# Two decoder layers on one core: bulk loads behind the stacking transfers, rows in two pairs, all keys projected first

## The chip, the cores and the metric

The kernel runs on one core of a Trainium2 chip. The metric is the device time of one execution in microseconds (us). The profile calls the engines PE (TensorE), DVE (VectorE), ACT (ScalarE), POOL (GpSimd) and SP (SyncE); PEld is TensorE's loading of weights.

## The reference

512 rows of 128 features pass through four stages, each added to the rows: attention over a graph, an expert layer with one expert of eight, a second graph attention, and an expert layer with two of eight. Before each stage the rows are normalised (mean and variance over the 128 features). The change touches the first stage alone:

```python
msg = h_neigh[None, :, :] + E[edge_types]           # 512 neighbours, 128 features
q = (h_target @ Wq.T + bq).reshape(Bt, H, DH)       # H = 8 heads of DH = 16
k = (msg @ Wk.T + bk).reshape(Bt, Bn, H, DH)
v = (msg @ Wv.T + bv).reshape(Bt, Bn, H, DH)
scores = einsum('bhd,bnhd->bhn', q, k) / sqrt(DH)   # masked where adjacency is 0, softmax over n
out = einsum('bhn,bnhd->bhd', attn, v) @ Wo.T + bo
```

## The kernel before, in words

Each engine runs its own list of instructions, written out by hand, and waits on semaphores; there is no planner. All loads are issued by SyncE (function from line 358) in the order of the program: x, the early weights in four pieces, the four adjacency tiles (line 371), a block of ones (374), bias rows (375), the first two weight chunks (377), and then the stacking transfers.

**Stacking.** fp32 accuracy is reached by splitting a projection into a high and a low part. ScalarE evicts the high part of a projection from PSUM (`project_hi`, L555), VectorE the low part (`low_part`, L878). The first pair of heads is projected directly in the stacked form ("k0", "k1", "q0a", "q0b"), the others once as a whole ("k", "q"); their rows are then copied inside SBUF by DMA into `k_st` and `q_st` (`stack_keys_hi`, `stack_keys_lo`, `stack_queries_hi`, `stack_queries_lo`, all issued through L325). SyncE copies keys of heads 2, 3 and 7 and most queries, GpSimd the keys of heads 4, 5 and 6, ScalarE one piece of head 3 and the high queries of pair 1. Each stacking call first waits for the projection's high or low part. `PROJ` (line 74) gives each projection its PSUM bank, and its order is the order in which the parts are counted on the semaphores `pr_mm`, `pr_hi`, `pr_lo`.

**Units.** A unit is the scores of one tile of 128 rows with one head, used for the row maximum: TensorE computes it (`score_a`, by the name `ps<-k_st,q_st` on L1258), VectorE adds the mask and takes the maximum (`row_max`, L890). There are 32, by halves of the rows (two tiles) and pairs of heads; `a_unit` (line 294) numbers them: units 0 to 3 are pair 0, units 4 to 7 pair 1, 8 to 11 pair 2, 12 to 15 pair 3 of the first half. TensorE works in the order written, with `score_b` (the transposed scores for the exponentials), `mask_back` (turning of the masks, L1294, the second time after unit 9) and `values` between the units.

**GpSimd.** It clears buffers, takes the powers of the row norms (`power`, L439), makes the mask of each adjacency tile (`mask_tile`, L482), issues its stacking copies, makes masks 2 and 3, adds the bias to the values (L498), and then splits weight chunks into high and low parts (`split`, L447, L450, L451): chunks 0 to 7, then small weights (L504 to L516, the last `wg_st`), then the power "ln2a" for the first half's second norm, then chunks 8 to 15 and the power "ln2b". A chunk is 256 KB; chunks are loaded in pairs with one semaphore for two, so a split of chunk 4 waits for chunk 5 too. SyncE loads chunks 2 and 3, a large block of late weights and chunks 4 to 12 behind its last stacking copy (lines 393 to 400).

**Rows at the start.** VectorE takes the statistics of all four tiles of x, then variances and the base of the power (`statistics` L839, `variances` L848 and L851), adds the edge vector to the neighbours (`msgT`, L872), and scales the four tiles (`scaled`, L858) once GpSimd's power is there.

Of the kernel before, what the change touches and what calls it, by code (L numbers as in the profile page):

```python
# [5 lines left out]
F32 = mybir.dt.float32  # L6
# [10 lines left out]
T = N // P  # L17
D = 128
# [47 lines left out]
POWERS = [("ln1", T), ("ln2a", 2), ("ln2b", 2), ("f0", 1), ("f1", 1), ("f2", 1), ("f3", 1),  # L66
# [7 lines left out]
PROJ = {"k0": 2, "k1": 3, "q0a": 7, "k": 6, "q": 2, "q0b": 4}  # L74
# [27 lines left out]
def build(nc, x, adj, early, late, rows, ones, bd, chunks, out):  # L102
# [16 lines left out]
    with ExitStack() as ctx:  # L119
# [174 lines left out]
        def a_unit(n):  # L294

            k, i = divmod(n, 4)
            hf, p = divmod(k, PAIRS)
            if k == 0:
                return hf, p, i // 2, i % 2
            return hf, p, 2 * hf + i % 2, i // 2  # L300
# [35 lines left out]
        def stack_keys_hi(eng, h, blocks=(0, 2)):  # L336

            eng.wait_ge(S["pr_hi"], PROJ_NO["k"] + 1)
            for b in blocks:
                stack(eng, key_rows(h, b), proj_hi[h * DH:(h + 1) * DH, 0, :], keys_stacked(h))  # L340
# [17 lines left out]
        def _(sp):  # L358
# [11 lines left out]
            for t in range(1, T):  # L370
                sp.dma_start(adj_sb[:, t, :], adj_t[t]).then_inc(ld_adj[t], 16)
            b = slice(3 * BLOCK, 4 * BLOCK)
            staged_ones = big[b, H:2 * H - 4, :]
            sp.dma_start(staged_ones, ones.rearrange("p (h n) -> p h n", h=H - 4)).then_inc(S["ld_ones"], 16)
            sp.dma_start(rows_sb[:, :], rows.partition_broadcast(P)).then_inc(S["ld_rows"], 16)
            for c in range(FRONT_CHUNKS):
                load_chunk(sp, c)

            sp.wait_ge(S["zeroed_k"], 1)
            stack_keys_hi(sp, 2)  # L380
            stack_keys_lo(sp, 2)
            stack_queries_lo(sp, 1)
            stack_keys_hi(sp, 3, (2,))
            stack_keys_lo(sp, 3)
            stack_queries_hi(sp, 2)
            stack_queries_lo(sp, 2)
# [30 lines left out]
        def _(pool):  # L417
# [5 lines left out]
            nc.gpsimd.memset(f_sb[:, :, D + 1:D + 2], 0.0)  # L423
            nc.gpsimd.memset(gate[:, :, :], 0.0)
            nc.gpsimd.memset(wT_st[:, :].bitcast(F32), 0.0).then_inc(S["zeroed"], 1)
# [50 lines left out]
            power("ln1")  # L476
# [9 lines left out]
            mask_tile(1)  # L486
            pool.wait_ge(S["zeroed_k"], 1)
# [59 lines left out]
        def _(act):  # L547
# [92 lines left out]
            project_hi("k1", k_st[:, 1, :], e_("bk0", 1, 2))  # L640
            project_hi("q0a", q_st[:, 0, half_cols(0)], e_("bq0"), half_cols(0))
            turned(1)
            project_hi("k", proj_hi[:, 0, :], e_("bk"))
# [179 lines left out]
        def _(dve):  # L823
# [44 lines left out]
            statistics(x_sb, range(T))  # L868
            variances(range(T), "ln1")

            dve.wait_ge(S["ld_keys"], 16)
            nc.vector.tensor_scalar(msgT[:, :], e_("hnT"), e_("e1"), None, ALU.add).then_inc(S["msg_made"], 1)  # L872
            scaled(x_sb, xn, range(T), "ln1", S["ln1"])
# [70 lines left out]
            for a in range(2):  # L944
                low_part(f"k{a}", second, k_st[second, a, :], k_st[second, a, :], e_("bk0", a, 2)[second, :])
            low_part("q0a", third, q_st[third, 0, half_cols(0)], q_st[third, 0, half_cols(0)], e_("bq0")[third, :],
                     half_cols(0))
            low_part("k", every, proj_lo[:, 0, :], proj_hi[:, 0, :], e_("bk"))
# [307 lines left out]
        def _(pe):  # L1256
# [18 lines left out]
            def values(i):  # L1275

                pe.wait_ge(S["ld_wv"], 16)
                pe.wait_ge(S["pr_lo"], PROJ_NO["k1" if i == 0 else "q0a"] + 1)
                for t in (2 * i, 2 * i + 1):
                    to = ps[:, V_BANKS[i], (t % 2) * 2 * P:(t % 2 + 1) * 2 * P]  # L1280
                    last = mm(to, msgT[:, tok(t)], e_("wv"))
                last.then_inc(S["v_mm"], 1)
# [16 lines left out]
            def score_a(n):  # L1299

                hf, p, t, a = a_unit(n)
                if p == 0:
                    pe.wait_ge(S["pr_lo"], PROJ_NO["q0b" if hf else "q0a"] + 1)
# [114 lines left out]
            project("k1", e_("wk0", 1, 2), msgT)  # L1418
# [3 lines left out]
            pe.wait_ge(S["ld_all"], 16)  # L1422
            project("k", e_("wk"), msgT)
# [483 lines left out]
```

## Time and profile before

| | |
|---|---|
| median of 3 runs | 158.14 us (158.0 to 159.84) |
| the profiled execution | 157.13 us |
| its span, first to last instruction | 155.3 us |
| busy, TensorE / weight loads | 146.4 us (94%) / 109.3 us (70%) |
| busy, VectorE / ScalarE / GpSimd | 117.4 / 95.4 / 85.4 us |
| granted TensorE clock | 0.999 of full speed |

Instructions on an engine are shown with start and length; the engine's idle time before one stands in square brackets, with what ended it. For a DMA issue the length is the time the issuing queue spends on it, and the time to landing is a number of its own. A busy TensorE is not one at its peak, since the ends of pipelined matmuls are modelled.

### The profile page before, as it was taken

What the parts mean: (1) busy time and instruction counts of PE and PEld (TensorE: products, weight loads), DVE (VectorE), ACT (ScalarE), POOL (GpSimd) and SP (SyncE); (2) the same over time, 40 slices, a digit from 0 to 9 for tenths busy, and PEclk for the clock granted to TensorE, in tenths of its full rate; (3) what the DMA queues carried; (4) which work ended last, traced back from release to release, by engine and by line L of the source; (5) the groups of instructions that cost most, each with busy time, mean ns of one, the idle gap of its engine ahead of it and who ended that gap; (6) DMA issues with size and microseconds to landing.
All of it is one profiled execution on the core that took longest, in us unless ns stands there. A gap on an engine that the chain in (4) does not pass through costs nothing.

```text
span 155.3 us, 2671 instructions
## 1 busy us (share of the span) xinstructions
PE 146.4 (94%) x854; PEld 109.3 (70%) x854; DVE 117.4 (76%) x339; ACT 95.4 (61%) x187; POOL 85.4 (55%) x120
## 2 busy tenths in 40 slices
PE   7898899899999999998999999879999999999991
PEld 2256576456686678786878988567888888888890
DVE  3779799666664289399959962946998999998973
ACT  3267668355789967069444367319894966876900
POOL 8879999979996999999547070310000033213030
PEclk9999999999999999999999999999999999999999
DMA  4997658998001984000000000000000000000002
GB/s 175 326 279 181 154 110 321 326 226 285 25 0 19 319 241 171 0 0 0 6 0 0 0 0 4 0 0 0 0 2 4 2 0 0 0 0 0 4 0 68
DMA packets 6925, 12.61 MB, mean 81 GB/s; under 512 B 1088, under 2 KB 1984, under 8 KB 6848
## 3 DMA queue, kind: packets, MB, share of 16 engines
q1 hardware_dynamic: 6224, 11.86, 25.4%
q0 software_dynamic: 288, 0.30, 0.9%
q10 hardware_dynamic: 400, 0.30, 0.7%
q8 instruction: 7, 0.11, 0.3%
q14 instruction: 6, 0.05, 0.1%
HBM read 10.22 MB, written 0.26 MB: 67 GB/s over the span
## 4 chain that ended last, share of the span: by engine, by line
PE 63%; POOL 11%; DVE 11%; ACT 5%; DMA 4%; issue 4%; POOLq 1%; DVEq 0%; ACTq 0%
PE ps L1258 59%; POOL w_lo L451 2%; DMA q_st<-h_lo 2%; POOL w_lo L450 2%; DMA x_sb<-in_x 2%; DVE xn L858 2%; POOL w_hi L447 2%; POOL root L439 2%; DVE stats L839 2%; POOL k_st L450 1%; ACT big L793 1%; PE ps L1324 1%; ACT part L612 1%; POOL k_st L451 1%; DVE w_hi L1164 1%
## 5 line engine op out<-in xcount | busy, mean ns | idle before, releaser
L473 POOL TENSOR_TENSOR o_sb<-o_sb,part 128x512 f32<-128x512 f32 x5 | 6.9, 1382 | 40.4 <-DVE part L1205 34.3
L890 DVE CUSTOM_DVE_ANT_0 ps<-ps,mask 128x512 f32<-128x512 f32 x32 | 22.0, 704 | 5.6 <-PE ps L1258 5.4
L793 ACT ACTIVATE big<-ps,early_sb 128x512 f32<-128x512 f32 x32 | 20.8, 684 | 8.4 <-PE ps L1258 8.3
L591 ACT ACTIVATE big<-ps 128x1024 f32<-128x1024 f32 x16 | 16.4, 1027 | 6.0 <-PE ps L1258 5.7
L1258 PE MATMUL ps<-q_st,k_st 128*128 128x256 f32 x64 | 18.3, 374 | 0.0
L1258 PE MATMUL ps<-k_st,q_st 96*128 96x512 f32 x32 | 13.9, 456 | 1.2 <-DVE mx L890 0.9
L1258 PE MATMUL ps<-maskT,identb 128*128 128x512 bf16 (+3 forms) x42 | 15.0, 357 | 0.0
L1258 PE MATMUL ps<-w_hi,h_hi 128*128 128x512 f32 (+1 forms) x36 | 14.1, 392 | 0.0
L1164 DVE TENSOR_TENSOR h_lo<-big,h_hi 128x512 fp32r<-128x512 f32 x16 | 12.6, 811 | 1.3 <-ACT h_hi L801 1.0
L1258 PE MATMUL ps<-w_lo,h_hi 128*128 128x512 f32 (+1 forms) x36 | 13.2, 368 | 0.0
L1258 PEld LDWEIGHTS ps<-q_st,k_st 128*128 128x128 f32 x64 | 12.5, 195 | 0.8
L1164 DVE TENSOR_TENSOR w_hi<-big,w_hi 128x512 fp32r<-128x512 f32 x16 | 12.4, 810 | 0.5 <-ACT w_hi L801 0.3
L439 POOL TENSOR_TENSOR root<-base,minus_half 128x1 f32<-128x1 f32 (+2 forms) x10 | 6.5, 659 | 9.9 <-DVE base L851 9.9
L1037 DVE SCALAR_TENSOR_TENSOR x<-ps,gate,x 128x128 f32<-128x128 f32 x32 | 11.2, 350 | 1.0
L1258 PE MATMUL ps<-w_hi,h_lo 128*128 128x512 f32 (+1 forms) x36 | 11.9, 371 | 0.0
L450 POOL TENSOR_TENSOR w_lo<-w_raw,w_hi 128x256 fp32r<-128x256 f32 x12 | 8.8, 736 | 1.0
L451 POOL TENSOR_TENSOR w_lo<-w_raw,w_hi 128x256 fp32r<-128x256 f32 x12 | 9.2, 763 | 0.0
L1258 PE MATMUL ps<-big,v_sb 128*32 128x256 f32 x128 | 8.6, 385 | 0.4 <-ACT maskT L569 0.4
L1258 PEld LDWEIGHTS ps<-k_st,q_st 96*128 96x128 f32 x32 | 5.8, 188 | 4.3 <-issue 1.5
L447 POOL TENSOR_SCALAR w_hi<-w_raw 128x512 fp32r<-128x512 f32 x12 | 7.6, 631 | 0.8 <-DMA w_raw<-in_chunks 0.8
L482 POOL TENSOR_SCALAR mask<-adj_sb 128x512 bf16<-128x512 int32 x4 | 7.7, 1929 | 0.3
L1258 PEld LDWEIGHTS ps<-maskT,identb 128*128 128x128 bf16 x42 | 4.1, 99 | 5.2 <-issue 3.1
(261 smaller groups left out, 401.9 us busy)
## 6 DMA issues: line engine op xcount, KB each, us to landing
w_raw<-in_chunks SPq DMA_DIRECT2D x12, 256.0 KB, 6.9
adj_sb<-in_adj SPq DMA_DIRECT2D x4, 256.0 KB, 4.6
k_raw<-in_chunks SPq DMA_DIRECT2D x4, 256.0 KB, 3.5
big<-in_chunks SPq DMA_DIRECT2D x4, 256.0 KB, 3.4
late_sb<-in_late SPq DMA_DIRECT2D x1, 988.5 KB, 7.4
sel<-late_sb SPq DMA_DIRECT2D x1, 512.0 KB, 10.4
q_raw<-in_chunks SPq DMA_DIRECT2D x2, 256.0 KB, 4.8
early_sb<-in_early SPq DMA_DIRECT2D x1, 387.0 KB, 3.3
```

The lines of the kernel that those rows point to most:

```text
L439: nc.gpsimd.tensor_tensor(root[:, a:b], base[:, a:b], minus_half[:, 0:b - a], ALU.pow)\
L447: then(nc.gpsimd.tensor_scalar(hi, raw, 1.0, 0.0, ALU.mult, ALU.add))
L450: nc.gpsimd.tensor_tensor(lo[:, half_cols(0)], raw[:, half_cols(0)], hi[:, half_cols(0)], ALU.subtract)
L451: nc.gpsimd.tensor_tensor(lo[:, half_cols(1)], raw[:, half_cols(1)], hi[:, half_cols(1)], ALU.subtract)\
L473: nc.gpsimd.tensor_tensor(acc[:, :], acc[:, :], part[:, e % 2, :], ALU.add).then_inc(S["acc_made"], 1)
L482: nc.gpsimd.tensor_scalar(mask[:, t, :], adj_sb[:, t, :], 0.0, MASKED, ALU.is_equal, ALU.mult)\
L591: nc.scalar.activation(big[:, 2 * h:2 * h + 2, :], ps[:, b:b + 2, :], ACT.Exp, scale=DH ** -0.5)\
L793: nc.scalar.activation(whole[:, c, :], ps[:, (c + 1) % 4, :], ACT.Gelu, bias=e_("fb1", i, E * KT)).then_inc(S["h_act"], 1)
L890: nc.vector.tensor_tensor_reduce(out=ps[:, n % 2, :], in0=ps[:, n % 2, :], in1=mask[:, t, :], scale=1.0, scalar=-3e38, op0=ALU.add, op1=AL ...
L1037: return nc.vector.scalar_tensor_tensor(out=x2[:, t, :], in0=ps[:, bank, i * D:(i + 1) * D], scalar=gate[:, t, e:e + 1], in1=(x1 if e == 0 ...
L1164: nc.vector.tensor_tensor(low[:, c, :], whole[:, c, :], high[:, c, :], ALU.subtract)\
L1258: return nc.tensor.matmul(out_, lhsT, rhs, start=start, stop=stop, skip_group_check=True)
```

## The change

The order of the projections becomes k0, k, q0a, k1, q, q0b (before k0, k1, q0a, k, q, q0b) on TensorE, ScalarE and VectorE, and their counts follow. The first norm is made in two pairs of tiles with a power each, and the message add stands between the statistics of the two pairs. SyncE issues adjacency tiles 2 and 3 behind the first three key copies, the ones behind the copies of head 3, and the bias rows and chunks 0 and 1 behind the queries of pair 2. Two of GpSimd's memsets (`gate`, `wT_st`) move behind the first two masks. Units 0 to 3 are numbered by head first, so that units 1 and 3 use tile 1.

```diff
-POWERS = [("ln1", T), ("ln2a", 2), ...
+POWERS = [("ln1a", 2), ("ln1b", 2), ("ln2a", 2), ...
-PROJ = {"k0": 2, "k1": 3, "q0a": 7, "k": 6, "q": 2, "q0b": 4}
+PROJ = {"k0": 2, "k": 6, "q0a": 7, "k1": 3, "q": 2, "q0b": 4}
...
             hf, p = divmod(k, PAIRS)
-            if k == 0:
-                return hf, p, i // 2, i % 2
             return hf, p, 2 * hf + i % 2, i // 2
...
-            for t in range(1, T):
+            def load_adj(t):
                 sp.dma_start(adj_sb[:, t, :], adj_t[t]).then_inc(ld_adj[t], 16)
+
+            load_adj(1)
             b = slice(3 * BLOCK, 4 * BLOCK)
             staged_ones = big[b, H:2 * H - 4, :]
+            sp.wait_ge(S["zeroed_k"], 1)
+            stack_keys_hi(sp, 2)
+            stack_keys_lo(sp, 2)
+            load_adj(2)
+            load_adj(3)
+            stack_queries_lo(sp, 1)
+            stack_keys_hi(sp, 3, (2,))
+            stack_keys_lo(sp, 3)
             sp.dma_start(staged_ones, ones.rearrange("p (h n) -> p h n", h=H - 4)).then_inc(S["ld_ones"], 16)
+            stack_queries_hi(sp, 2)
+            stack_queries_lo(sp, 2)
             sp.dma_start(rows_sb[:, :], rows.partition_broadcast(P)).then_inc(S["ld_rows"], 16)
             for c in range(FRONT_CHUNKS):
                 load_chunk(sp, c)
-
-            sp.wait_ge(S["zeroed_k"], 1)
-            stack_keys_hi(sp, 2)
-            stack_keys_lo(sp, 2)
-            stack_queries_lo(sp, 1)
-            stack_keys_hi(sp, 3, (2,))
-            stack_keys_lo(sp, 3)
-            stack_queries_hi(sp, 2)
-            stack_queries_lo(sp, 2)
             sp.wait_ge(S["ld_ones"], 16)
...
-            nc.gpsimd.memset(f_sb[:, :, D + 1:D + 2], 0.0)
-            nc.gpsimd.memset(gate[:, :, :], 0.0)
-            nc.gpsimd.memset(wT_st[:, :].bitcast(F32), 0.0).then_inc(S["zeroed"], 1)
+            nc.gpsimd.memset(f_sb[:, :, D + 1:D + 2], 0.0).then_inc(S["zeroed"], 1)
...
             pool.wait_ge(S["zeroed"], 1)
-            power("ln1")
+            power("ln1a")
+            power("ln1b")
...
             mask_tile(0)
             mask_tile(1)
+            nc.gpsimd.memset(gate[:, :, :], 0.0)
+            nc.gpsimd.memset(wT_st[:, :].bitcast(F32), 0.0).then_inc(S["zeroed"], 1)
...
-            project_hi("k1", k_st[:, 1, :], e_("bk0", 1, 2))
+            project_hi("k", proj_hi[:, 0, :], e_("bk"))
             project_hi("q0a", q_st[:, 0, half_cols(0)], e_("bq0"), half_cols(0))
             turned(1)
-            project_hi("k", proj_hi[:, 0, :], e_("bk"))
+            project_hi("k1", k_st[:, 1, :], e_("bk0", 1, 2))
...
-            statistics(x_sb, range(T))
-            variances(range(T), "ln1")
-
+            statistics(x_sb, [0, 1])
+            variances([0, 1], "ln1a")
             dve.wait_ge(S["ld_keys"], 16)
             nc.vector.tensor_scalar(msgT[:, :], e_("hnT"), e_("e1"), None, ALU.add).then_inc(S["msg_made"], 1)
-            scaled(x_sb, xn, range(T), "ln1", S["ln1"])
+            statistics(x_sb, [2, 3])
+            variances([2, 3], "ln1b")
+            scaled(x_sb, xn, [0, 1], "ln1a", S["ln1"])
+            scaled(x_sb, xn, [2, 3], "ln1b", S["ln1"])
...
-            for a in range(2):
+            def first_keys_low(a):
                 low_part(f"k{a}", second, k_st[second, a, :], k_st[second, a, :], e_("bk0", a, 2)[second, :])
+
+            first_keys_low(0)
+            low_part("k", every, proj_lo[:, 0, :], proj_hi[:, 0, :], e_("bk"))
             low_part("q0a", third, ...)
-            low_part("k", every, proj_lo[:, 0, :], proj_hi[:, 0, :], e_("bk"))
+            first_keys_low(1)
             row_max(0)
...
-                pe.wait_ge(S["pr_lo"], PROJ_NO["k1" if i == 0 else "q0a"] + 1)
+                pe.wait_ge(S["pr_lo"], PROJ_NO["k1"] + 1)
...
-                    pe.wait_ge(S["pr_lo"], PROJ_NO["q0b" if hf else "q0a"] + 1)
+                    pe.wait_ge(S["pr_lo"], PROJ_NO["q0b" if hf else ("k1" if a else "q0a")] + 1)
...
             turn(0)
-            project("k1", e_("wk0", 1, 2), msgT)
+            pe.wait_ge(S["ld_all"], 16)
+            project("k", e_("wk"), msgT)
             turn(1)
             pe.wait_ge(S["xT1"], 1)
             project("q0a", e_("wq0"), xT, half_cols(0))
-            pe.wait_ge(S["ld_all"], 16)
-            project("k", e_("wk"), msgT)
+            project("k1", e_("wk0", 1, 2), msgT)
```

## Rows read from the trace of the kernel before

**Rows 1.** The chain that ended last in order of time: start us, us, what

```profile
49.61 0.60 POOL w_hi L447
...
65.02 0.66 POOL root L439
...
66.10 0.59 PE ps L1409 x2
```

**Rows 2.** Timeline of GpSimd: start us, us, engine, line, operation [idle before <-releaser]

```profile
32.65 0.62 POOL L447 TENSOR_SCALAR w_hi<-w_raw 128x512 fp32r<-128x512 f32 x1 [0.81 <-DMA w_raw<-in_chunks]
...
47.13 0.25 POOL L516 TENSOR_TENSOR wg_st<-late_sb,wg_st 128x32 fp32r<-128x32 f32 x1
47.59 0.74 POOL L439 TENSOR_TENSOR root<-base,minus_half 128x2 f32<-128x2 f32 x1 [0.20 <-DVE base L851]
```

**Rows 3.** Timeline of SyncE's queue, issues alone

```profile
5.89 0.93 SPq L313 DMA_DIRECT2D w_raw<-in_chunks  x2
10.83 1.48 SPq L325 DMA_DIRECT2D k_st<-h_hi  x2
12.99 0.65 SPq L325 DMA_DIRECT2D q_st<-h_lo  x1
...
20.75 0.59 SPq L325 DMA_DIRECT2D k_st<-h_lo  x1
21.38 1.06 SPq L313 DMA_DIRECT2D w_raw<-in_chunks  x2
22.95 3.68 SPq L313 DMA_DIRECT2D w_raw<-in_chunks  x4
```

**Rows 4.** DMA issues at 23.5, 13.5, 16.3, 5, 0.8 us: KB each, us to landing

```profile
w_raw<-in_chunks SPq DMA_DIRECT2D x1, 256.0 KB, 9.2
q_st<-h_lo SPq DMA_DIRECT2D x1, 64.0 KB, 3.0
q_st<-h_lo SPq DMA_DIRECT2D x1, 64.0 KB, 2.0
big<-in_ones SPq DMA_DIRECT2D x1, 256.0 KB, 6.8
x_sb<-in_x SPq DMA_DIRECT2D x1, 256.0 KB, 2.7
```

**Rows 5.** Timeline of the first 12 us, all engines

```profile
3.97 0.31 POOL L424 MEMSET gate<- 128x256 f32 x1
4.22 0.53 POOL L425 MEMSET wT_st<- 128x512 f32 x1
4.85 0.48 DVE L872 TENSOR_SCALAR msgT<-early_sb 128x512 f32<-128x512 f32 x1
5.09 1.12 POOL L439 TENSOR_TENSOR root<-base,minus_half 128x4 f32<-128x4 f32 x1 [0.35 <-DVE base L851]
6.57 3.95 POOL L482 TENSOR_SCALAR mask<-adj_sb 128x512 bf16<-128x512 int32 x2
8.54 0.69 ACT L555 ACTIVATE k_st<-ps,early_sb 128x512 fp32r<-128x512 f32 x1 [0.43 <-PE ps L1258]
10.05 0.69 ACT L555 ACTIVATE h_hi<-ps,early_sb 128x512 fp32r<-128x512 f32 x1
11.37 3.16 POOL L325 DMA_DIRECT2D k_st<-h_hi  x6 [0.86 <-ACT h_hi L555]
```

**Rows 6.** Timeline: units 4, 12 and 14, the fourth mask and its turning

```profile
16.09 0.70 PE L1258 MATMUL ps<-k_st,q_st 96*128 96x512 f32 x2 [0.29 <-DMA q_st<-h_lo]
18.05 1.92 POOL L482 TENSOR_SCALAR mask<-adj_sb 128x512 bf16<-128x512 int32 x1
20.20 0.61 PE L1294 MATMUL ps<-identb,mask 128*128 128x128 bf16 x8
22.10 0.41 PE L1258 MATMUL ps<-k_st,q_st 96*128 96x512 f32 x1
23.88 0.40 PE L1258 MATMUL ps<-k_st,q_st 96*128 96x512 f32 x1
```

More of the change, by code:

```diff
@@ L62 @@
 LOAD_OF = {c: i for i, (a, b) in enumerate(LOADS) for c in range(a, b)}
-POWERS = [("ln1", T), ("ln2a", 2), ("ln2b", 2), ("f0", 1), ("f1", 1), ("f2", 1), ("f3", 1),
+POWERS = [("ln1a", 2), ("ln1b", 2), ("ln2a", 2), ("ln2b", 2), ("f0", 1), ("f1", 1), ("f2", 1), ("f3", 1),
           ("ln4a", 2), ("ln4b", 1), ("ln4c", 1)]
```

## The prediction

> **What bounds the kernel now.** I read the chain that ended last first, in order of time. The change touches the first 25 us, so what matters is who hands the attention stretch over to the feed-forward stretch. From the split at 49.61 to the power at 65.02 the chain runs through GpSimd alone, splitting weight chunks and ending in the power for the second half's norm, behind which TensorE turns those rows at 66.10 [rows 1]. So GpSimd's order of work sets the pace of the middle. Then its own timeline [rows 2]: it is idle 0.81 us before chunk 4's split at 32.65, because that chunk's pair of loads has not landed; its last work before the power "ln2a" ends at 47.38, and that power starts at 47.59, released by VectorE's base, with only 0.20 us of idle. **Two chains meet there within 0.2 us:** attention (TensorE, VectorE), and GpSimd's splits. A gain in attention alone is worth 0.2 us at most; a loss on either side beyond that shows in full.
>
> **What feeds GpSimd's chain.** SyncE's queue [rows 3]: the last bulk issue of the first microseconds ends at 6.82, then it has nothing to do until the keys' high part is there at 10.74, and from 10.83 to the last stack, issued at 20.75, it issues nearly without a gap; chunk 2 goes out at 21.38 and the four chunks 4 to 7 from 22.95, one per 0.43 us at first. So anything put between the stacks moves chunk 2 and all behind it. The landings [rows 4]: the chunk whose issue began about 23.4 (chunk 5) landed 9.2 us later, at 32.6, which is GpSimd's wait.
>
> **The parts.**
>
> 1. *First keys and rows in pairs.* The message add started at 4.85 right behind all statistics and the base [rows 5]. With two tiles' statistics taken out ahead of it, it starts sooner by up to 0.7 us: half of the 1.4 us between the landing of x, issued at 0.73 and 2.7 us on its way [rows 4], and 4.85. Its own load is issued behind x and may hold it, so I take half of that, 0.35. The projections and their evictions keep number and size: what was "k1" between the two turns is now "k", and "k1" comes where "k" was. The keys' high part, before at 10.74 [rows 5], comes out near 8.9, in the place of k1's, which ended at 9.23 [rows 5], less 0.3. But the stacking queue next waits for the queries' low part, which it issued at 12.99 as soon as it was there [rows 3], and the queries still stand behind all three key projections: they gain only what the message add gains. I take 0.3, so 12.7. Bounds: 0.0 to 0.7.
>
> 2. *Bulk loads moved.* Six issues leave the stretch before 6.82, which was followed by idle time: worth nothing to SyncE. Adjacency tiles 2 and 3 go behind the lows of head 2. There the queue waits for the queries' low part anyway (keys' three issues from 9.0 to 11.1, two loads to 12.0, wait to 12.7): nothing. Ones, rows, chunk 0 and chunk 1 stand behind that wait, among stacks that were issued back to back: 4 x 0.46 us (0.93 for two [rows 3]) = 1.85 us later for all behind. Chunk 2 then goes at 21.38 - 0.3 + 1.85 = 22.9, **1.6 us later** (bounds 1.15 to 1.85), and chunk 5 at 25.0. Rings at that time hold the same late work as before, so I give chunk 5 the same 9.2 us: landed at 34.2.
>
> 3. *What it buys.* The queries' low stack of pair 1 took 3.0 us behind the bulk loads, a later one 2.0 [rows 4], and unit 4 was waiting for it at 16.09 [rows 6]. Now issued at 12.7 and landed in 2.0 to 3.0, it arrives at 14.7 to 15.7; with the high part from ScalarE's queue I take 15.1. Unit 4 gains 1.0 us.
>
> 4. *Where that gain goes.* GpSimd: two powers of 0.74 [rows 2] for one of 1.12 [rows 5] are 0.36 us more, up to 0.6 with the second base put behind the message add; the two memsets put behind the masks are 0.31 + 0.53 = 0.84 us [rows 5]. The masks, which ended at 10.52, and the memsets end at 11.75 to 12.0. Before, the stack issues began at 11.37, 0.63 us after the high part came; whether that is a start-up time I can't tell, so they start at 11.9 to 12.6, 0.5 to 1.2 us later. Mask tiles 2 and 3 then end not at 19.97 but at 20.5 to 21.2 [rows 6], and TensorE's turning of them, which ran at 20.20 with no visible wait and would now be wanted near 19.3, stalls for them; units 10 and on stand behind it. Further, unit 12 ran at 22.10 and unit 14 at 23.88 [rows 6]. Unit 12 needs the low queries of pair 3, which now are issued near 20.4 and land at 22.4 to 22.8; unit 14 needs the lows of head 7, issued near 20.75 + 1.6 = 22.35 and landed at 24.35 or later with the 2.0 of [rows 4]. So the gain of 1.0 is a loss of 0.5 to 0.7 from unit 12 on, with bounds 0.2 to 1.3. TensorE is busy through the rest of attention, and I let it recover nothing: VectorE's base is ready at 47.5 + 0.6 = 48.1.
>
> 5. *GpSimd's chain.* Its own shift of 0.5 to 1.2 us eats the 0.81 us of idle before chunk 4, so by its own work it would be there at 32.4 to 33.1; the chunk lands at 34.2. The bias rows, issued near 17 and wanted at 20.6, are covered by the masks if they land within 3.6 us; if not, the wait for chunk 5 still covers about 1 us more. From 32.65 to 47.38 the work is the same, so it reaches the power at 47.38 + 1.6 = 49.0, later than attention's 48.1. The power starts 49.05 - 47.59 = **1.4 to 1.5 us later**.
>
> 6. *Behind it.* TensorE turned the second rows at 66.10 straight behind GpSimd's power [rows 1]; both come 1.4 later, and no idle time of GpSimd stands between 49.6 and 65 to take it up.
>
> **Sum:** against the profiled execution's own 157.13 us (span 155.3, 1.8 around it): 157.13 + 1.4 = 158.5. The median of the runs shown is 158.14, 1.0 above it; carried over, 158.14 + 1.4 = **159.5**.
>
> **A rule against step 2.** The row has 9.2 us for a load of 256 KB in this stretch. The Trainium skill's page "DMA: Bandwidth & Descriptors" (Anatomy of one DMA) fits a transfer issued by GpSimd at about 2.0 us plus its bytes over 436 GB/s, which for 256 KB is an estimate of 2.6 us. By that, chunk 5 would land at 27.6 and never hold GpSimd, and the sum would be that of rival A. The profile speaks against it, since the load queues behind others; I hold to the row.
>
> **Rivals.**
>
> A. *Chunk 5 does not follow its issue (faster side).* Its landing may be set by how fast the engines clear the whole stretch, and before 21 us there is now less waiting on them. If it lands by about 32.4, GpSimd, with the early end of its shift (0.5), loses its 0.81 us idle instead: -0.3, and attention must keep 0.3 of unit 4's gain. For it: the loads between 21 and 32 are the same and a lone 256 KB load landed in 2.7 us [rows 4]. Against: chunk 5 is issued 1.6 us later into queues that were not full at 21 us. It decides where chunk 5 lands before 32.65. Time: 158.14 - 0.4 = 157.7; with the late end of GpSimd's shift or attention's loss of 0.6 it is +0.4, 158.5. Chance 0.27 for this whole case.
>
> B. *The ones hold SyncE (slower side, large).* The ones landed in 6.8 us before [rows 4]; now issued at 14.65, they are awaited at 18.4. If they took 6.8 again, they would land at 21.45, 3.0 us after SyncE wants them; stacks of pair 3 and head 7 and chunks 2 to 5 all slip 3.0 more, and the sum is 159.5 + 3.0 = 162.5. It decides from a landing of 3.75 us. For it: only that row; against it: two adjacency tiles are all the bulk just ahead of them, and 2.7 us was enough for a lone load. Chance 0.08.
>
> C. *Attention sets the end of the stretch.* GpSimd's masks at the late end and head 7's lows landing with 2.6 to 3.0 us behind rows and chunks 0 and 1 make attention 1.7 to 2.5 later, past GpSimd's 1.6: 160.0 to 160.7. Against: 776 KB have about 4 us to clear. Chance 0.12.
>
> **Numbers.** Forecast case 0.53, its own range 158.8 to 160.1 (steps 2 and 5 at their bounds, and 0.3 of scatter). A 0.27 (157.7 to 158.6), C 0.12, B 0.08. The range that holds eight in ten: 157.6 to 160.8. A change of this kernel within 2% (3.2 us) can hardly be told from none; only B passes that upward, and no case passes it downward, since the two chains that meet at 47.5 allow no 3 us. Faster 0.02, within 0.89, slower 0.09.
>
> **What would show it.** Step 1: the high keys' eviction ends near 8.9, SyncE's first stack near 9.0. Step 3: unit 4 on TensorE near 15.1. Step 4: a wait of TensorE for the masks near 20, unit 14 after 24.3. Step 2: chunk 2 issued near 22.9. Step 5: GpSimd's idle before chunk 4 well over 1 us, released by the load, and the power "ln2a" near 49.0 with no idle before it. I am wrong if chunk 4's split starts at 32.7 or sooner, or if that power is again released by VectorE.

## The result, and the profile after

The changed kernel takes **163.74 us** (median of 4, 162.19 to 164.43) against 158.07 us (157.13 to 159.84) for the kernel before: a ratio of 1.0385, interval 1.0331 to 1.0438. By the medians it is slower by 5.7 us; the prediction said 159.5 us, with a range that ended at 160.8. Some executions of every kernel fall into a slower state: here and below the ratios and intervals leave them out, while the medians and the ranges in us hold every execution (in x8 two of four, and the traced one, are of that kind). The profiled execution took 164.38 us with a span of 162.6 us, 7.3 us more than the 155.3 of before.

The chain of waits that ended last, start us and us of each piece, shows where (the pieces of the first 30 us and around the hand-over):

```profile
12.41 3.16 DMA q_st<-h_lo
...
18.75 1.05 issue
19.81 1.17 PE ps L1265 x5
21.64 1.46 PE ps L1265 x8
23.10 4.64 issue
27.74 1.64 PE ps L1265 x4
...
54.90 0.73 POOL root L438
...
73.40 0.59 PE ps L1416 x2
```

TensorE has nothing to do from 23.10 to 27.74, and a first time from 18.75 to 19.81, ahead of unit 8. The turning of the second half's rows, at 66.10 before [rows 1], is now at 73.40: 7.30 later, and the whole difference of the spans. So everything is lost before it. Unit 12 stands at 27.74, at 22.10 before [rows 6]: 5.64 of the 7.30 are lost by then. Of these 4.64 are the idle time just ahead of it; the other 1.00 was lost before that. In the timeline of GpSimd the power "ln2a" is:

```profile
49.67 0.25 POOL L518 TENSOR_TENSOR wg_st<-late_sb,wg_st 128x32 fp32r<-128x32 f32 x1
54.90 0.73 POOL L438 TENSOR_TENSOR root<-base,minus_half 128x2 f32<-128x2 f32 x1 [4.98 <-DVE base L853]
```

It was at 47.59 [rows 2] and is released by VectorE's base again, after 4.98 us of idle. Attention, not GpSimd, sets the end of the stretch.

The profile names nothing that ended these idle times ("issue"). In the kernel units 8 and 12 are the first that wait for the stacks of pairs 2 and 3, so what they waited for is read from SyncE's queue (start us, us of the issue) and from the landings (KB each, us from issue to landing). The stack of pair 3's low queries was issued at 20.42, and 20.42 + 7.2 = 27.6; that of pair 2's at 16.04, and 16.04 + 3.7 = 19.7:

```profile
8.41 1.24 SPq L323 DMA_DIRECT2D k_st<-h_hi  x2
...
12.41 0.51 SPq L323 DMA_DIRECT2D q_st<-h_lo  x1
...
14.23 0.58 SPq L382 DMA_DIRECT2D big<-in_ones  x1
14.86 1.14 SPq L323 DMA_DIRECT2D q_st<-h_hi  x2
16.04 0.59 SPq L323 DMA_DIRECT2D q_st<-h_lo  x1
16.68 0.58 SPq L385 DMA_DIRECT2D rows_sb<-in_rows  x1
17.30 0.93 SPq L311 DMA_DIRECT2D w_raw<-in_chunks  x2
18.36 0.51 SPq L323 DMA_DIRECT2D k_st<-big  x1
18.91 1.46 SPq L323 DMA_DIRECT2D q_st<-h_hi  x2
20.42 0.60 SPq L323 DMA_DIRECT2D q_st<-h_lo  x1
21.06 1.22 SPq L323 DMA_DIRECT2D k_st<-h_hi  x2
22.33 0.59 SPq L323 DMA_DIRECT2D k_st<-h_lo  x1
22.96 1.09 SPq L311 DMA_DIRECT2D w_raw<-in_chunks  x2
```

The DMA issues at 12.4, 16.0, 16.7, 18.4, 20.4, 22.3 and 25.1 us:

```profile
q_st<-h_lo SPq DMA_DIRECT2D x1, 64.0 KB, 3.2
q_st<-h_lo SPq DMA_DIRECT2D x1, 64.0 KB, 3.7
rows_sb<-in_rows SPq DMA_DIRECT2D x1, 264.0 KB, 5.7
k_st<-big SPq DMA_DIRECT2D x1, 256.0 KB, 8.2
q_st<-h_lo SPq DMA_DIRECT2D x1, 64.0 KB, 7.2
k_st<-h_lo SPq DMA_DIRECT2D x1, 32.0 KB, 5.9
w_raw<-in_chunks SPq DMA_DIRECT2D x1, 256.0 KB, 7.9
```

A stack of 64 KB took 2.0 us before [rows 4]; pair 2's now takes 3.7, with the ones and two adjacency tiles newly ahead of it, and pair 3's takes 7.2. The broadcast bias rows take 5.7, the copy of the ones 8.2.

The table by stretch (us, busy time and count of each engine, granted clock, DMA share, GB/s) shows the second part of the loss:

```profile
19.00:21.00 2.00, 1.19 (x7) 0.97 (x8) 0.93 (x5) 0.12 (x1) 1.31 (x1) 1.00 0.92 247
21.00:23.00 2.00, 2.00 (x18) 1.51 (x16) 1.80 (x7) 1.39 (x2) 0.50 (x1) 1.00 1.08 211
23.00:25.00 2.00, 0.10 (x1) 0.00 (x0) 0.59 (x3) 1.50 (x2) 2.00 (x4) 1.00 0.89 149
25.00:27.00 2.00, 0.00 (x0) 0.00 (x0) 0.00 (x0) 0.00 (x0) 1.92 (x4) 0.50 1.07 198
27.00:29.00 2.00, 1.26 (x4) 0.89 (x4) 0.46 (x1) 0.00 (x0) 1.92 (x4) 0.50 1.02 345
29.00:31.00 2.00, 2.00 (x9) 1.60 (x8) 1.02 (x4) 0.36 (x1) 1.92 (x4) 0.50 0.98 392
```

Two things are to be seen. The engines of the DMA are busy all the time (a share of 0.9 to 1.1), yet from 21 to 27 they move only 149 to 211 GB/s, and 345 to 392 right behind. And TensorE, which lay idle from 23.10 on, is granted half of its clock (0.50, the level of 1.2 GHz) from 25 to 31, four microseconds of that with work to do. In the timeline of TensorE unit 12's first matmul takes 0.76 us against 0.41 before [rows 6] (in the run e4 below, at the full clock, it takes 0.47):

```profile
27.74 0.76 PE L1265 MATMUL ps<-k_st,q_st 96*128 96x512 f32 x1 [4.64 <-issue]
```

From unit 12 to attention's end, the addition into x on VectorE, 25.65 us pass (27.74 to 53.39), and 23.98 before (22.10 to 46.08). 5.64 + 1.67 = 7.31: the span's difference is complete.

### The profile page after: what moved, and what is told of

Read it like the earlier page. It is cut to its first block, busy times and chain, and to the rows that moved or that the text cites. A ratio compares the mean times of both kernels' runs of the same rounds, so it can differ in the third digit from the quotient of the medians.

```text
span 162.6 us, 2673 instructions
## 1 busy us (share of the span) xinstructions
PE 148.3 (91%) x854; PEld 110.6 (68%) x854; DVE 118.0 (73%) x340; ACT 95.3 (59%) x187; POOL 85.6 (53%) x121
## 4 chain that ended last, share of the span: by engine, by line
PE 61%; POOL 10%; DVE 10%; issue 7%; ACT 4%; DMA 4%; POOLq 1%; SPq 0%; DVEq 0%; ACTq 0%
PE ps L1265 57%; DMA early_sb<-in_early 2%; DMA q_st<-h_lo 2%; POOL w_lo L450 2%; POOL w_lo L449 2%; DVE xn L860 2%; POOL w_hi L446 2%; POOL k_st L449 1%; POOL root L438 1%; PE ps L1331 1%; ACT big L795 1%; ACT part L614 1%; DVE stats L841 1%; POOL k_st L450 1%; DVE w_hi L1171 1%
## 5 line engine op out<-in xcount | busy, mean ns | idle before, releaser
L472 POOL TENSOR_TENSOR o_sb<-o_sb,part 128x512 f32<-128x512 f32 x5 | 6.9, 1382 | 40.3 <-DVE part L1212 34.2
L1265 PE MATMUL ps<-k_st,q_st 96*128 96x512 f32 x32 | 14.9, 485 | 7.1 <-issue 5.7
L1265 PE MATMUL ps<-q_st,k_st 128*128 128x256 f32 x64 | 19.3, 390 | 0.0
L1265 PE MATMUL ps<-maskT,identb 128*128 128x512 bf16 (+3 forms) x42 | 15.8, 375 | 0.0
L438 POOL TENSOR_TENSOR root<-base,minus_half 128x1 f32<-128x1 f32 (+1 forms) x11 | 6.9, 628 | 15.5 <-DVE base L853 15.5
L1265 PEld LDWEIGHTS ps<-q_st,k_st 128*128 128x128 f32 x64 | 13.3, 207 | 1.0
L1171 DVE TENSOR_TENSOR w_hi<-big,w_hi 128x512 fp32r<-128x512 f32 x16 | 12.4, 810 | 0.5 <-ACT w_hi L803 0.3
L584 ACT CAST q_st<-ps 32x256 fp32r<-32x256 f32 x8 | 2.9, 364 | 10.8 <-PE ps L1331 10.6
```

The source lines that it names most:

```text
L438: nc.gpsimd.tensor_tensor(root[:, a:b], base[:, a:b], minus_half[:, 0:b - a], ALU.pow)\
L472: nc.gpsimd.tensor_tensor(acc[:, :], acc[:, :], part[:, e % 2, :], ALU.add).then_inc(S["acc_made"], 1)
L1171: nc.vector.tensor_tensor(low[:, c, :], whole[:, c, :], high[:, c, :], ALU.subtract)\
L1265: return nc.tensor.matmul(out_, lhsT, rhs, start=start, stop=stop, skip_group_check=True)
```

## The experiments

The theory after the comparison was: the bulk loads that now stand between the stacks make the stacks land late (a), TensorE stalls for them, and the half clock behind the stall adds to it (b). Rivals: the other half of the change (pairs of rows, keys first, memsets behind the masks) does it; or SyncE's queue alone is late. In each case the comparison is with the kernel before in the same series (157.2 us in the first eight runs, about 157.5 in the later ones).

**e1: only the bulk loads back.** The changed kernel with all six loads ahead of the stacks.

```diff
             load_adj(1)
+            load_adj(2)
+            load_adj(3)
+            sp.dma_start(staged_ones, ...)
+            sp.dma_start(rows_sb[:, :], rows.partition_broadcast(P))...
+            for c in range(FRONT_CHUNKS):
+                load_chunk(sp, c)
             sp.wait_ge(S["zeroed_k"], 1)
... (the same six loads are taken out below)
```

> The changed kernel with the loads of adjacency tiles 2 and 3, ones, bias rows and chunks 0 and 1 back ahead of all stacking copies; the rest of the change stays. Queue theory (the stacks of pair 3 and head 7 land late because bias rows, two chunks and the ones' copy are ahead of them in the same rings, 7.2 us for the pair's low queries): these stacks land in 2 to 3 us again, unit 12 runs near 21.5 to 22.5, 157.3 to 158.3 us. Rival (the pairs of rows, the moved memsets or the new order of projections cost the time): stays at 161 us or more.

Measured: 157.31 us (10 runs, 157.21 to 157.81), ratio 1.001, 0.9989 to 1.0031. The whole loss goes with the bulk loads. Pair 3's low queries, issued at 18.10, landed in 2.0 us. The rest of the change makes no difference in the time, although the power came at 47.78, released by VectorE:

```profile
47.78 0.72 POOL L438 TENSOR_TENSOR root<-base,minus_half 128x2 f32<-128x2 f32 x1 [0.94 <-DVE base L853]
```

**e2: only the bulk loads moved.** The kernel before with the new order of SyncE's queue and nothing else.

> The kernel before with nothing but the new places of the bulk loads in SyncE's queue. Queue theory: the same stall of TensorE before unit 12, 3.5 to 5 us, 162 to 165 us. Rival (rest of the change costs it): 157.5 to 159 us.

Measured: 165.08 us (163.43 to 165.47), ratio 1.0435, 1.0336 to 1.0535. The low queries of pair 3 landed in 6.9 us, and TensorE's chain has a hole of 2.76 us at 25.75 ahead of unit 12, less than the 3.5 to 5 expected. Here 1.93 us were lost already at unit 4 (18.02 against 16.09), whose low queries took 4.3 us to land. So the new places of the loads do it without the rest of the change. Whether the rest takes about 1 us off beside it (165.1 against 163.7, in two series) is not clear: the two kernels' times overlap. The rival "the other half does it" falls.

**e4: the clock.** The changed kernel with 36 matmuls of 256 columns ahead of unit 12, whose results nobody reads.

```diff
+                    if n == 12:
+                        for _ in range(36):
+                            mm(ps[:, 6, 2 * P:4 * P], idle[:, :], idle[:, :]...)
```

> The changed kernel with 36 matmuls of 256 columns on a constant tile written between unit 11 and unit 12, in the stall of TensorE; they need 3.9 us at full clock and their results are read by nobody. If the granted clock of 0.5 from 25 to 31.6 us adds to the stall: the clock stays at 1.0, unit 12 to 15 run at full speed and the time is 1.0 to 1.5 us below the changed kernel, 162.3 to 162.8. If the half clock is hidden behind VectorE: no change, 163.7. If the fill is longer than the stall: slower.

Measured: 161.72 us (161.28 to 161.93), ratio 1.0236, 1.0159 to 1.0313. The table by stretch has the full clock throughout:

```profile
25.00:27.00 2.00, 1.95 (x18) 1.50 (x16) 0.00 (x0) 0.00 (x0) 1.92 (x4) 1.00 1.04 227
27.00:29.00 2.00, 1.90 (x11) 1.44 (x11) 1.23 (x3) 0.37 (x2) 1.92 (x4) 1.00 0.98 387
```

From unit 12 (27.10) to the addition into x (50.84) 23.74 us pass, 1.9 fewer than in the changed kernel. So the half clock costs about 1.9 us by the traces, a little more than the 1.0 to 1.5 expected. TensorE's stall for the stack is still there, filled and not gone: unit 12 comes only 0.64 us sooner. (The times themselves, 161.72 and 163.74, are of two series.)

**e5: rows and chunks early, the ones and two adjacency tiles between.**

> The changed kernel with bias rows and chunks 0 and 1 back ahead of the stacks; adjacency tiles 2 and 3 and the ones stay where the change put them. Queue theory with 776 KB as the load that matters: low queries of pair 3 land in 2 to 3.5 us, unit 12 near 22, 157.5 to 158.5 us. Rival (the ones' load and its 256 KB copy, or the adjacency tiles, are what delays the stacks): 160 us or more.

Measured: 158.35 us (157.79 to 160.69, 10 runs), ratio 1.0068, 1.0034 to 1.0102. Pair 3's low queries landed in 2.0 us. The ones and the adjacency tiles between the stacks cost about 1 us (158.35 against 157.31), the rows and chunks the rest. That 1 us is in the trace ahead of unit 8: TensorE is idle 0.70 us there, for pair 2's stack, whose low queries took 3.5 us, and not at all ahead of unit 12.

**e3: chunks 0 and 1 behind the last stack**, rows and ones between.

```diff
-            for c in range(FRONT_CHUNKS):
-                load_chunk(sp, c)
             sp.wait_ge(S["ld_ones"], 16)
...
             stack_keys_lo(sp, 7)
+            for c in range(FRONT_CHUNKS):
+                load_chunk(sp, c)
```

> The changed kernel with chunks 0 and 1 behind the last stack instead of between the stacks; bias rows and ones stay between. By bytes ahead in the queue (rows, two chunks and the ones' copy, 1032 KB, made a 7.2 us landing of the low queries of pair 3, 5.2 over the undisturbed 2.0; so 5.0 us per MB), 520 KB give 4.6 us: issued near 19.5, landed near 24, unit 12 there 3.5 us sooner than in the changed kernel. Then GpSimd should be the bound, as in the prediction: chunks 0 and 1 issued near 22, landed at 25 to 27, power ln2a at 48.5 to 50 with no wait for VectorE, 159 to 160.5 us. Rival (GpSimd's chain has more slack): 158.5 us or less with that power released by VectorE.

Measured: 158.96 us (158.69 to 161.37), ratio 1.0103, 1.0057 to 1.015. The low queries landed in 2.7 us, where 4.6 were expected. Here GpSimd is the bound, but not by the wait that step 5 of the prediction had: its timeline waits for the rows, then for chunks 0 and 1, never for chunk 5, and goes into the power without idle time:

```profile
21.45 2.80 POOL L500 TENSOR_TENSOR v_sb<-v_sb,rows_sb 128x256 f32<-128x256 f32 x4 [1.06 <-DMA rows_sb<-in_rows]
...
26.36 0.62 POOL L446 TENSOR_SCALAR w_hi<-w_raw 128x512 fp32r<-128x512 f32 x1 [1.49 <-DMA w_raw<-in_chunks]
...
49.41 0.72 POOL L438 TENSOR_TENSOR root<-base,minus_half 128x2 f32<-128x2 f32 x1
```

**e8: ones and rows early, chunks 0 and 1 between.** My theory by then was the plain amount: so many KB ahead of a stack, so much later.

> The changed kernel with ones and bias rows ahead of all stacks, and chunks 0 and 1 where the change put them, between the stacks. By bytes ahead (two chunks and the ones' copy, 768 KB): the low queries of pair 3 land in 5.9 us, issued near 19.3, landed near 25.2; 160 to 162 us. Rival (the bias rows, a broadcast read, are the slow part): landing under 4 us, 158.5 us or less.

Measured: 158.13 us (157.35 to 160.81, 10 runs), ratio 1.005, 1.0024 to 1.0075; the low queries landed in 2.7 us, not 5.9. The theory of the amount, in the form of so many us per KB, falls. Rows without chunks between: 2.7 us; chunks without rows (and without the load of the ones): 2.7 us; all: 6.9 to 7.2. It isn't a sum.

**e6: another queue.** The changed kernel with the stacks of pair 3 and head 7 issued from ScalarE's queue, ahead of and behind its first exponentials.

> The changed kernel, all bulk loads where it has them, but the six stacks of pair 3 and head 7 issued from ScalarE's queue (queries behind first_ones(3), keys behind the first exponentials). If the stacks wait in line behind the bulk of their own queue: on another queue they land in 2 to 3.5 us, unit 12 near 22, unit 14 near 24.5, 158.5 to 160 us. If all queues share one exhausted bandwidth: landings of 5 us or more, stall of TensorE still over 3 us, 162 us or more.

Measured: 160.1 us (159.34 to 160.51), ratio 1.0182, 1.0136 to 1.0227. Neither side of the expectation came out: the time lies between them. The stacks left earlier, at 16.54 for the low queries and at 19.36 for head 7's low keys. The DMA issues of ScalarE's queue (median where there are two):

```profile
q_st<-h_lo ACTq DMA_DIRECT2D x1, 64.0 KB, 4.0
k_st<-h_hi ACTq DMA_DIRECT2D x2, 32.0 KB, 5.5
k_st<-h_lo ACTq DMA_DIRECT2D x1, 32.0 KB, 7.2
```

A transfer of 32 KB from a queue with no bulk load in it takes 7.2 us, and TensorE waits for it until 26.5. So the place in SyncE's queue is not all of it: the engines behind both queues are slow. The Trainium skill's page "DMA: Bandwidth & Descriptors" (Issuing engines are not separate DMA queues) says that DMAs started by different engines run on the same 16 DMA engines in the end and interleave there; by that rule, the trace agrees.

**The last batches.** What about rows and chunks together? Four variants of the changed kernel, each with one thing else, were run in one series.

**x1: a plain load in the place of the broadcast.** The rows are loaded early; where they stood, a plain load of 256 KB stands whose data nobody reads.

```diff
+            sp.dma_start(rows_sb[:, :], rows.partition_broadcast(P))...   # behind adj 1
...
-            sp.dma_start(rows_sb[:, :], rows.partition_broadcast(P))...
+            sp.dma_start(x2[:, :, :], chunks[2]...).then_inc(S["ld_rows"], 16)
```

> The changed kernel with the bias rows' broadcast load back in the first microseconds, and in its place between the stacks a plain load of 256 KB (one piece for each partition) whose data nobody reads; the copy of the bias rows waits for both. So the same amount goes through the engines in the same order, and only the broadcast is gone from between the stacks. If it is the broadcast that puts the engines out of step, pair 3's low queries land in 3.5 us or less, as with chunks 0 and 1 alone between (2.7), and the time is 158 to 159.5 us. If it is the amount between the stacks (about 1 MB with the ones and the chunks), they land in 6 us or more as in the changed kernel (7.2), and the time is 162 or more.

**x2: one chunk fewer between.**

> The changed kernel with chunk 1 alone issued behind the last stack; broadcast rows and chunk 0 stay between. If each bulk load behind the broadcast keeps the slowest engine behind, 256 KB less gives about half back: pair 3's low queries land in about 4 us, and the time is 158.5 to 160.5 (chunk 1, wanted with chunk 0 by GpSimd's first split, may itself hold that split a little). If the broadcast alone did it whatever follows, they stay at 6 us or more and the time at 162 or more; but then the run without both chunks (2.7) would not fit.

**x3: the copy of the ones behind head 7's stacks.**

> The changed kernel with the copy of the ones (and SyncE's wait for their load) behind head 7's stacks instead of ahead of pair 3's. In the changed kernel that copy spread over the 16 engines from 23.0 to 26.8 us and stands just ahead of pair 3's stacks in every engine. If the copy of the ones is the brake, pair 3's low queries land in 3.5 us or less and unit 12 runs near 23.5: 159 us. If the lag comes from rows and chunks (chunk 1 took 7.8 us ahead of that copy), they still take 5 us or more and the time is 161.5 or more.

**x4: the same transfers, chunks ahead of rows.**

```diff
-            sp.dma_start(rows_sb[:, :], rows.partition_broadcast(P))...
             for c in range(FRONT_CHUNKS):
                 load_chunk(sp, c)
+            sp.dma_start(rows_sb[:, :], rows.partition_broadcast(P))...
```

> The changed kernel with chunks 0 and 1 issued ahead of the bias rows, at the same place between the stacks. The same bytes, in another order. If it is what follows the broadcast that keeps the engines apart, chunks 0 and 1 land in about 3.2 us as in the run with early rows, and pair 3's low queries, with only the copy of the ones between, in 4 to 5 us: 159.5 to 161.5 us. If only the sum of the bytes counts, the low queries take 6.4 to 7.2 us as before and the time is 163 to 164. GpSimd's copy of the bias rows waits about 1 us longer in either case.

Measured against 157.66 us of before:

| run | time, us | ratio, interval | pair 3's low queries land in |
|---|---|---|---|
| x1 | 159.14 (158.74 to 161.6) | 1.0085, 1.0038 to 1.0132 | 3.5 us |
| x2 | 159.66 (158.55 to 162.89) | 1.0096, 1.0044 to 1.0149 | 3.6 us |
| x3 | 159.08 (158.81 to 159.65) | 1.0082, 1.0041 to 1.0123 | 4.4 us |
| x4 | 159.66 (159.04 to 161.08) | 1.0132, 1.0081 to 1.0183 | 4.3 us |

For x1, x2 and x4 the expected times and landings of the theory "the broadcast, and what follows it" came out. But x3 missed: it was to stay at 161.5 or more, with a landing of 5 us or more, if the lag came from rows and chunks, and gave 159.08 and 4.4. Each of four different edits took most of the loss away (1.4 to 2.0 us are left of 5.7), and all had run on one chip, on which the changed kernel had not. That left the chip as a rival. So the changed kernel, two of these variants and e2 ran side by side.

> The changed kernel, unchanged, once more, beside variants of it on the same chip. If the order of the bulk loads is what makes the engines fall out of step, it is again 162 to 164.5 us with pair 3's low queries landing in 6.4 to 7.2 us, and the variants stay near 159.5. If the size of the effect belongs to the chip or the occasion, it comes near the variants: 159.5 to 161 us, landing in 3.5 to 4.5 us; or the variants come near it.

> The changed kernel with a plain load between the stacks in the place of the broadcast rows (which are loaded early), once more; the plain load's data is read by nobody. If the broadcast is the cause it is again near 159 us with 3.5 us for pair 3's low queries, wherever the changed kernel itself stands; if the amount is the cause and the chip sets the size, it stands within 1 us of the changed kernel.

> The changed kernel with chunks 0 and 1 ahead of the bias rows, once more. If the order is the cause it is again near 159.7 us (4.3 us for pair 3's low queries) while the changed kernel beside it is at 162 or more; otherwise both are alike within 1 us.

> The kernel before with only the new order of SyncE's queue, once more. It gave 165.1 us with pair 3's low queries in 6.9 us. If the order is the cause it gives 163.5 to 165.5 again; if the chip sets the size, it moves together with the changed kernel and stands about 1 us above it.

Measured against 157.46 us of before (4 runs each):

| run | time, us | ratio, interval | pair 3's low queries land in |
|---|---|---|---|
| x5, the changed kernel | 163.05 (162.92 to 163.34) | 1.0352, 1.0326 to 1.0378 | 6.3 us |
| x6, plain load for rows | 158.59 (158.51 to 159.38) | 1.0077, 1.0045 to 1.0109 | 3.2 us |
| x7, chunks then rows | 159.29 (159.12 to 159.38) | 1.011, 1.0085 to 1.0134 | 3.7 us |
| x8, only the order of the loads | 165.69 (163.27 to 166.51) | 1.0427, 1.0353 to 1.0501 | 7.0 us |

The rival falls: on one chip the changed kernel is at 163.05 and the same transfers with two neighbours swapped at 159.29. The order, with the broadcast ahead of the chunks, is the cause, and 3.8 us hang on it. The tables by stretch of x5, of x6 and of x7, in this order, show what the DMA does from 19 us on:

```profile
19.00:21.00 2.00, 1.14 (x7) 0.91 (x8) 0.93 (x5) 0.17 (x1) 1.20 (x1) 1.00 0.97 223
21.00:23.00 2.00, 2.00 (x19) 1.57 (x17) 1.81 (x7) 1.39 (x2) 1.26 (x2) 1.00 1.08 224
23.00:25.00 2.00, 0.15 (x2) 0.00 (x0) 0.64 (x3) 1.50 (x2) 2.00 (x4) 1.00 0.87 181
```

```profile
19.00:21.00 2.00, 1.55 (x12) 1.11 (x10) 1.54 (x6) 0.57 (x1) 1.92 (x2) 1.00 1.14 392
21.00:23.00 2.00, 1.95 (x17) 1.38 (x14) 1.80 (x5) 1.40 (x3) 2.00 (x4) 1.00 0.61 139
23.00:25.00 2.00, 1.28 (x9) 0.97 (x9) 1.21 (x5) 1.58 (x3) 1.92 (x4) 1.00 0.37 116
```

```profile
19.00:21.00 2.00, 1.34 (x9) 1.10 (x10) 1.28 (x6) 0.31 (x1) 1.27 (x1) 1.00 0.93 338
21.00:23.00 2.00, 1.96 (x17) 1.38 (x14) 1.80 (x5) 1.40 (x3) 0.13 (x1) 1.00 0.89 167
23.00:25.00 2.00, 0.68 (x4) 0.53 (x5) 0.61 (x4) 1.49 (x2) 2.00 (x4) 1.00 0.64 126
```

From 19 to 21 us all three have their engines fully busy (0.93 to 1.14), but 223 GB/s pass in x5, 392 with the plain load and 338 with the chunks ahead. Over these 2 us x5 falls 0.34 and 0.23 MB behind the other two. It goes on busy at 181 to 224 until 25 us, when the others have little left to do (shares of 0.37 and 0.64). A low rate at busy engines is not x5's alone, though: x7 has 167 GB/s at a share of 0.89 from 21 to 23, and the kernel before 179 at 0.83 from 17 to 19. Nor does the amount moved decide: from 19 to 25 us x5 moves 1.26 MB and x7 1.26, yet pair 3's low queries have landed at 24.2 in x7 and only at 26.6 in x5.

A second reading, of the trace's own records: each transfer's semaphore gets 16 increments, one from each DMA engine. First and last of them, in us from the span's start:

```
                    bias rows     copy of the ones
kernel before      10.7 - 12.2      19.7 - 19.9
after              19.6 - 22.4      22.7 - 26.6
x5 (after again)   19.4 - 21.6      22.8 - 25.6
e3 (no chunks)     19.6 - 21.3      20.9 - 22.3
e8 (rows early)     8.9 -  9.4      21.0 - 21.6
x6 (plain load)     7.4 -  8.3      22.0 - 23.0
x7 (rows last)     20.7 - 22.7      22.1 - 23.6
x4 (same as x7)    21.1 - 23.8      22.4 - 24.5
```

(The times in x3's expectation, 23.0 to 26.8, count from a start 0.2 us earlier.) Where the broadcast stands between the stacks, the engines end it 1.7 to 2.8 us apart. That is not peculiar to a broadcast: the ones' plain load ended 9.7 to 11.8 in the kernel before, 2.0 us apart, and the broadcast in e8 only 0.5 apart. What differs is the copy behind it. In e3, x4 and x7, with nothing but the copy behind the broadcast, the engines are 1.4 to 2.1 us apart there, and with the plain load 1.0; in the changed kernel, with two chunks between, they are 2.8 to 3.8 us apart. A transfer has landed when the last engine is done, so each later stack waits for the slowest one. The Trainium skill's page "DMA: Bandwidth & Descriptors" (Why a DMA increments its semaphore by 16 and not by 1) describes the split over up to 16 engines and the count that is full only with the last; by that, the records agree. That the spread is what delays the stacks is argued from these records: no run changed it by itself.

Packets of 2 KB took 84 ns (the median) in most stretches of these kernels; from 22 to 24 us they took 196 ns on average in the changed kernel, 179 in x5, 130 in x6 and 145 in x7, and 153 from 18 to 20 us in the kernel before, at its own copy of the ones. What inside the engines or the memory doubles them is **open**: the broadcast read, the two chunks behind it and the copy of the ones within the memory of the core have to meet, as any one of them taken out of the way brings the landing down, and no run tells more.

**e7: a version to beat both.** e1 with the two memsets behind the fourth mask and the low queries ahead of the first row maximum on VectorE.

> The changed kernel with all bulk loads ahead of the stacks, the memsets of gate and wT_st behind the fourth mask instead of the second, and the low part of the queries made before the first row maximum. With bulk early the power ln2a had 0.94 us of idle before it, so attention alone is the bound: unit 4 0.3 to 0.5 us sooner (15.5), masks 3 and 4 0.8 us sooner. Expected 156.6 to 157.0 us, 0.2 to 0.6 below the kernel before. Rival (the landing of the low queries is set by GpSimd's and ScalarE's stacks beside it, whatever the moment of its issue): unit 4 stays near 15.9, 157.0 to 157.4.

Measured: 158.04 us (156.72 to 160.83, 12 runs), ratio 1.0024, 0.9994 to 1.0054. Attention ends 0.56 us earlier than in e1 (the addition into x at 45.71 against 46.27), and the profiled execution took 156.72 us, but the median is no better than that of before and misses the 156.6 to 157.0 expected. No version beats the kernel before measurably.

## Why the prediction was wrong, step by step

**Bound of the kernel before.** Two chains that meet within 0.2 us at the power: that reading held, and e1 and e3 show a kernel on either side of it. In e1 attention releases GpSimd, in e3 GpSimd goes through without a wait.

**Step 1** held within its bounds. The message add started at 4.48, 0.37 us sooner (0.35 forecast), and the low queries' stack was issued at 12.41 (12.7). Only the first stack was off, at 8.41 for 9.0, and the sum doesn't use it.

**Step 2** held in the issue times: chunk 2 at 22.96 (22.9). Chunk 5, issued about 25.1, landed in 7.9 us at 33.0 (34.2). The row's 9.2 us was the near one. By the Trainium skill's page "DMA: Bandwidth & Descriptors" (Anatomy of one DMA), whose fit is for transfers issued by GpSimd, with an estimate of 2.6 us for these bytes, it would have landed at 27.7, and the trace does not agree: the load had others ahead of it. GpSimd didn't wait for chunk 5, since it was itself late: the bias rows, 5.7 us on their way where I had given them 3.6 and named the wait of 1 us behind it, held it 2.19 us:

```profile
16.38 3.93 POOL L482 TENSOR_SCALAR mask<-adj_sb 128x512 bf16<-128x512 int32 x2
22.50 2.78 POOL L500 TENSOR_TENSOR v_sb<-v_sb,rows_sb 128x256 f32<-128x256 f32 x4 [2.19 <-DMA rows_sb<-in_rows]
...
34.20 0.61 POOL L446 TENSOR_SCALAR w_hi<-w_raw 128x512 fp32r<-128x512 f32 x1
```

Chunk 4's split starts at 34.20, the very number predicted, for another reason. That is a coincidence and no hit.

**Step 3** had the mechanism and was off in size. The low queries landed in 3.2 us, just over the upper bound of 3.0, and unit 4 ran at 15.66 instead of 15.1: a gain of 0.43 us instead of 1.0.

**Step 4 is the one that failed.** Of its GpSimd part the masks came out nearly, at 20.31 (20.5 to 21.2 predicted), but TensorE's wait for them did not: the turning runs at 21.04, 0.7 us after they were ready and with no idle time before it. What held TensorE up there was unit 8, which the step never looked at: pair 2's low queries took 3.7 us where they had taken 2.0, and TensorE was idle for 1.05 us at 18.75. Its issue time for pair 3's low queries held, 20.42 (20.4). But it had them land in 2.0 to 2.4 us, taken from a row of a stretch with no bulk load under way [rows 4], and they took 7.2; head 7's low keys, 2.0 predicted, took 5.9. The term "attention +0.5 to 0.7" measured 7.3: 4.64 are the stall ahead of unit 12, 1.00 was lost before it (unit 8's wait, less the gain at unit 4), and 1.67 is the half clock behind it, which the prediction didn't have at all. e1 (2.0 us), x5 (6.3) and x7 (3.7) show that landing moving with the bulk loads and their order alone.

**Steps 5 and 6.** GpSimd finished its work ahead of the power at 49.92, where I had 49.0: it would have cost about 2.3 us by itself, but attention, at 54.65, hides it. In e3, where attention is quick, GpSimd is the bound, and the run is 1.6 us above the kernel before by its ratio, near the forecast 1.4. But its waits are those for the rows and chunks 0 and 1 and not the one for chunk 5, so the nearness is luck and confirms only that GpSimd can set the end. The hand-over at 66.10 then passes on what arrives, as predicted: 7.3 in, 7.3 out.

**The rivals.** C was the right place: attention sets the end, by stacks landing late behind rows and chunks. Its size was wrong. I gave those stacks 2.6 to 3.0 us, with the sentence "776 KB have about 4 us to clear". That counted only rows and chunks. SyncE's queue from the ones to pair 3's low queries carries 256 + 128 + 64 + 264 + 512 + 256 + 128 + 64 = 1672 KB, or 1.71 MB; the stretch from 17 to 25 us moved what was on the way at 149 to 247 GB/s, and 64 KB behind that can't take 2 us. A sum with the rate of before's own stretch would have warned. The row of its table by stretch is

```profile
17.00:19.00 2.00, 1.72 (x11) 1.18 (x10) 1.98 (x7) 0.93 (x2) 1.92 (x2) 1.00 0.83 179
```

179 GB/s at a share of 0.83, or 216 at a full one: 1.71 MB from 14.5 us on are through at 22.4 to 24.1. For the low queries issued at 20.42 that is an estimate of up to 3.6 us even without the effect of order, and x6 and x7 show about that, 3.2 and 3.7. On their chip the other 2.6 us (6.3 in x5 against 3.7 in x7) come from the order, and no row of before shows it. B did not happen to any effect: the ones landed in 4.1 us, and SyncE issued its copy of them at 18.36, about 0.1 us after its last load. A did not happen either: chunk 5 landed at 33.0, after 32.65.

**In sum, by causes** (on the chip of x5 to x8): the rest of the change about 0 where the stacks come in time (e1), the bulk loads between the stacks with a plain load for the broadcast or with the chunks ahead of it +1.1 to 1.8 us (x6, x7; TensorE still lies idle 0.45 to 0.71 us ahead of unit 8 and 0.77 to 1.37 ahead of unit 12), and the broadcast ahead of the chunks another +3.8 to 4.5. Of the 3.8 between x5 and x7, unit 12's later start is 2.4 in the traces (26.73 against 24.32) and TensorE's half clock behind it about 1.6 (25.32 us from unit 12 to the addition into x, against 23.76), 4.0 together where the medians differ by 3.8.

## What to carry to other kernels

Before bulk loads are put between small transfers that something waits for, add up every KB in front of each of them, copies within the core's memory included, and divide by the rate that the table by stretch shows there with the engines busy, not by the rate of a lone load. Then try the neighbours in another order: swapping a broadcast load with two plain ones gave back 3.8 us with the same bytes. And where a stall of TensorE of some microseconds is forecast, add the matmuls behind it at the duration of the lower clock, taken from rows at that level.

## What the runs showed of the hardware that was not expected

- The landing time of a small transfer is no sum over what is ahead of it. With the broadcast rows between the stacks and no chunks 64 KB took 2.7 us, with two chunks and no rows 2.7, with the rows ahead of the chunks 6.3 to 7.2, and with the chunks ahead of the rows 3.7 to 4.3.
- Busy DMA engines can move a third less: a share of 0.97 with 223 GB/s in x5, of 0.93 with 338 in x7, over the same 2 us of the same list of transfers in another order.
- The 16 engines end one transfer up to 2.8 us apart at the broadcast and up to 3.8 us at the copy behind it and the chunks, against 0.3 us at that copy in the kernel before. In e6, with 2.9 us at that copy, 32 KB from another issuing engine's queue took 7.2 us.
- After an idle stretch of TensorE from 23.10 to 27.74 its granted clock was 0.50 until 31 us; with 36 small matmuls put into that stretch it stayed at 1.00, and the kernel took 161.72 us instead of 163.74.
